# Three changes to the order of work: split weights scheduled step by step, four context places, lent PSUM banks

**Profiler page.** One profiled execution on the slowest core, in us unless ns is written; L12 is line 12 of the kernel. 1 busy time (PEld: TensorE's weight loads), 2 busy tenths in 40 slices (PEclk: granted clock), 3 DMA queues, 4 the chain that ended last, 5 costly groups with the idle time before them and its releaser, 6 DMA issues.

```text
span 3315.3 us, 37040 instructions
## 1 busy us (share of the span) xinstructions
PE 2979.5 (90%) x14360; PEld 2265.9 (68%) x14360; DVE 1800.8 (54%) x3488; ACT 1221.7 (37%) x2713; POOL 708.3 (21%) x308
## 2 busy tenths in 40 slices
PE   7877899897988599999989999798999998999979
PEld 4532344343344288888878889687888887888868
DVE  0123978769697244554555465454465455455444
ACT  1111232232323234443444444344354444444333
POOL 0012644524453102111101111021111210211101
PEclk9987799898999799999999999799999999999989
DMA  4310002011012101101101101131110100101111
GB/s 170 149 46 35 13 26 87 13 46 44 26 38 76 51 13 39 39 26 52 39 14 52 36 32 36 43 113 46 39 39 26 52 26 26 52 26 39 39 39 62
DMA packets 29630, 154.64 MB, mean 47 GB/s; under 512 B 5312, under 2 KB 10432, under 8 KB 13968
## 3 DMA queue, kind: packets, MB, share of 16 engines
q1 hardware_dynamic: 29456, 152.27, 13.2%
HBM read 150.29 MB, written 1.84 MB: 46 GB/s over the span
## 4 chain that ended last, share of the span: by engine, by line
PE 70%; DVE 15%; ACT 8%; issue 3%; DMA 2%; POOL 1%; SPq 0%; ACTq 0%; DVEq 0%; POOLq 0%
PE ps L959 12%; PE ps L1053 11%; PE ps L1165 5%; PE ps L1166 5%; PE ps L1167 5%; PE ps L1184 4%; PE ps L1182 4%; PE ps L1183 4%; PE ps L1219 3%; ACT w_hi L1261 3%; PE ps L972 3%; PE ps L1093 2%; DVE scratch L1834 2%; DVE buf L1747 2%; PE ps L1206 2%
## 5 line engine op out<-in xcount | busy, mean ns | idle before, releaser
L870 POOL TENSOR_TENSOR w_lo<-raw,w_hi 128x2048 fp32r<-128x2048 f32 (+1 forms) x80 | 331.7, 4146 | 1895.8 <-ACT w_hi L1261 1895.8
L1182 PE MATMUL ps<-ctx_hi,w_hi 128*128 128x376 f32 x1024 | 349.9, 342 | 3.3 <-DVE q_lo L1591 2.6
L1183 PE MATMUL ps<-ctx_lo,w_hi 128*128 128x376 f32 x1024 | 345.8, 338 | 0.0
L1184 PE MATMUL ps<-ctx_hi,w_lo 128*128 128x376 f32 x1024 | 345.4, 337 | 0.0
L1880 POOL TENSOR_TENSOR buf<-buf,r 128x896 f32<-128x896 f32 x128 | 276.2, 2163 | 237.0 <-DVE buf L1747 195.3
L1165 PE MATMUL ps<-w_hi,ctx_hi 128*128 128x512 f32 (+1 forms) x768 | 308.8, 402 | 8.7 <-DVE ctx_lo L870 4.9
L1166 PE MATMUL ps<-w_lo,ctx_hi 128*128 128x512 f32 (+1 forms) x768 | 304.7, 397 | 0.0
L1167 PE MATMUL ps<-w_hi,ctx_lo 128*128 128x512 f32 (+1 forms) x768 | 303.7, 395 | 0.0
L1532 ACT ACTIVATE scratch<-ps,soft 112x376 f32<-112x376 f32 x256 | 147.1, 574 | 406.3 <-DVE soft L1830 406.2
L1747 DVE TENSOR_TENSOR_SCAN buf<-w,ps 128x448 f32<-128x448 f32 x256 | 268.9, 1073 | 18.4 <-PE ps L1132 8.4
L1219 PE MATMUL ps<-pt,v_hi 128*128 128x224 f32 (+1 forms) x768 | 221.4, 323 | 63.1 <-DVE pt L870 63.1
(11 more groups left out here) (228 smaller groups left out, 6186.9 us busy)
## 6 DMA issues: line engine op xcount, KB each, us to landing
raw<-weights SPq DMA_DIRECT2D x80, 1024.0 KB, 4.8
plain<-weights SPq DMA_DIRECT2D x40, 1024.0 KB, 4.8
r<-ctxT SPq DMA_DIRECT2D x5, 752.0 KB, 6.1
r<-ctx_tok SPq DMA_DIRECT2D x4, 768.0 KB, 7.1
row_raw<-ctxT SPq DMA_DIRECT2D x16, 188.0 KB, 2.5
k<-ctxT SPq DMA_DIRECT2D x3, 752.0 KB, 9.7
w<-ctxT SPq DMA_DIRECT2D x3, 752.0 KB, 12.4
x<-xT SPq DMA_DIRECT2D x2, 896.0 KB, 12.4
```

The costliest lines, as they stand in the source:

```text
L870: return e.tensor_tensor(dst, src, hi.bitcast(F32), ALU.subtract)
L1182: e.matmul(ps[:, bank, 0:SP], hi, ctx_pair[0][:, bb, ct, :], start=ct == 0, stop=False)
L1183: e.matmul(ps[:, bank, 0:SP], hi, ctx_pair[1][:, bb, ct, :], start=False, stop=False)
L1184: m = e.matmul(ps[:, bank, 0:SP], lo, ctx_pair[0][:, bb, ct, :], start=False, stop=ct == CT - 1)
```

**Starting point.**

- time, median of 3 runs: 3319.87 us (3318.05 to 3320.55)
- time of the profiled execution: 3317.11 us
- its span in the profile: 3315.3 us
- PE (TensorE matmul) busy: 2979.5 us (90%)
- DVE (VectorE) busy: 1800.8 us (54%)
- ACT (ScalarE) busy: 1221.7 us (37%)
- POOL (GpSimd) busy: 708.3 us (21%)
- chain of waits, share by engine: PE 70%; DVE 15%; ACT 8%; issue 3%; DMA 2%

**Task.**

```python
# attention 0
q = jnp.einsum('blh,oh->blo', h_english, w_q)
k = jnp.einsum('bsh,oh->bso', h_lojban, w_k)
v = jnp.einsum('bsh,oh->bso', h_lojban, w_v)
probs = jax.nn.softmax(jnp.einsum('blh,bsh->bls', q, k) / jnp.sqrt(jnp.float32(h)), axis=-1)
context = jnp.einsum('bls,bsh->blh', probs, v)
x = h_english + alpha * jnp.einsum('blh,oh->blo', context, w_o)

# recurrent layer, twice
xa = _ln(x, ln1_w, ln1_b)
sx = jnp.concatenate([state[:, i0 + 1][:, None], xa[:, :-1]], axis=1) - xa
xxx = xa + sx * maa_x
t = jnp.tanh(xxx @ maa_w1).reshape(B, L, 5, -1)
m = jnp.einsum('blfd,fdc->blfc', t, maa_w2)      # xw, xk, xv, xr, xg = xa + sx * (maa + m)
...
w = jnp.exp(-jnp.exp(time_decay + jnp.tanh(xw @ decay_w1) @ decay_w2))
# r, k, v, g are 512 x 512 products of xr, xk, xv, xg
def step(s, inp):
    k_l, v_l, w_l, r_l = inp
    a = k_l[..., :, None] * v_l[..., None, :]
    out = jnp.einsum('bhs,bhst->bht', r_l, faaaa * a + s)
    return (a + w_l[..., None] * s, out)
_, outs = jax.lax.scan(step, s0, seq)
x = x + (group_norm(outs) * g) @ Wo.T
xc = _ln(x, ln2_w, ln2_b)                        # then xk2, xr2 by the same shift
x = x + jax.nn.sigmoid(xr2 @ fWr.T) * (jnp.square(jax.nn.relu(xk2 @ fWk.T)) @ fWv.T)

# late block: two attentions of 16 heads (K = 128, a bias row added to keys and values), MLP 512-2048-512
x = res + _cross_attention(_layer_norm(x, ...), ctx, ...)
x = x + jax.nn.gelu(h @ w_fc1 + b_fc1, approximate=False) @ w_fc2 + b_fc2
```

**Change tried.** Three parts. (1) The first three split weights become four scheduled pieces each: the copy on ScalarE, two subtraction pieces (the VectorE one has nothing to do for these weights) and the load of the next on the DMA queue. (2) `vs[0]` and `vs[1]` serve as a fourth place for contexts in attention 0. (3) The scheduler may lend banks 0 to 5 to other products before the first scan work and after the last scan work of each bank; the estimates of many durations are set anew. The functions that issue instructions keep what they do.

```diff
-        made = chain([work("PE", 3.2, "r_product", tag, co, after=[w, *inputs, *after], bank=True) for co in range(CT)])
+        made = chain([work("PE", 3.05, "r_product", tag, co, after=[w, *inputs, *after], bank=True) for co in range(CT)])
...
-                    m = work("PE", 0.45, "r_mix", *at, name, ct, after=[*tanh, *after], bank=True)
-                    d = work("DVE", 0.62, "r_mixed", *at, name, ct, of=m)
+                    m = work("PE", 0.76, "r_mix", *at, name, ct, after=[*tanh, *after], bank=True)
+                    d = work("DVE", 0.68, "r_mixed", *at, name, ct, of=m)
...
     for n in range(PLAIN, PLAIN + NW):
-        before = [work("ACT", 2.0, "weights", n, after=before)]
+        hi = work("ACT", 3.4, "w_hi", n, after=before)
+        low = [work("DVE", 2.6, "w_lo_second", n, after=[hi]), work("POOL", 4.5, "w_lo_first", n, after=[hi])]
+        before = [work("SP", 6.0, "w_load", n, after=low)]
     return works
+SCAN_FILLS = ("r_spread", "r_gather", "r_centre", "r_dev", "r_widey")
+def scan_banks(w):
+
+    name = w.piece[0]
+    if name in ("r_spread", "r_kv", "r_start", "r_scan"):
+        return 2 * (w.piece[1] % 2), 2 * (w.piece[1] % 2) + 1
+    if name in ("r_gather", "r_y"):
+        return (4,)
+    return (5,) if name in ("r_centre", "r_centred", "r_dev", "r_stdy", "r_widey", "r_gated") else ()
...
-    owner = {bank: None for bank in SIDE_BANKS}
+    owner = {bank: None for bank in (*SIDE_BANKS, *SCAN_BANKS)}
+    held = {bank: [w for w in works if bank in scan_banks(w)] for bank in SCAN_BANKS}
+    todo = {bank: sum(w.piece[0] in SCAN_FILLS for w in held[bank]) for bank in SCAN_BANKS}
+    begun = {bank: False for bank in SCAN_BANKS}
...
+    def side_bank(bank):
+
+        if begun.get(bank):
+            if todo[bank] or any(w.end is None for w in held[bank]):
+                return None
+            return max([w.end + hop for w in held[bank]] + [bank_free(bank) or 0.0]) if bank_free(bank) is not None else None
+        return bank_free(bank)
+
     while ready:
         begins = []
         for w in ready:
-            at = max([free[w.engine]] + [a.end + (hop if a.engine != w.engine else 0.05) for a in w.after])
+            at = max([free[w.engine]] + [a.end + (0.05 if a.engine == w.engine else after_product if a.engine == "PE" else hop) for a in w.after])
             bank = None
             if w.needs_bank:
-                open_banks = [(bank_free(b), b) for b in SIDE_BANKS if bank_free(b) is not None]
+                open_banks = [(side_bank(b), b) for b in owner if side_bank(b) is not None]
...
     def attention_0(hf):
         fetch(2)
-        for bb in range(3):
+        for bb in range(HB):
             do("ctx0_load", hf, bb)
...
-                if step - 2 + 3 < HB:
-                    do("ctx0_load", hf, step - 2 + 3)
...
-        keyT = [flat(a[:, :, :])[:, 0:CT * SP].rearrange("p (a b) -> p a b", a=CT) for a in (rs[0], ks[0], ws[0])]
-        tok = [flat(a[:, :, :])[:, 0:3 * D].rearrange("p (a b) -> p a b", a=3) for a in (rs[1], ks[1], ws[1])]
+        keyT = [flat(a[:, :, :])[:, 0:CT * SP].rearrange("p (a b) -> p a b", a=CT) for a in (rs[0], ks[0], ws[0], vs[0])]
+        tok = [flat(a[:, :, :])[:, 0:3 * D].rearrange("p (a b) -> p a b", a=3) for a in (rs[1], ks[1], ws[1], vs[1])]
...
             def ctx0_load(hf, bb):
-                i = bb % 3
-                if bb >= 3:
-                    q.wait_ge(*WEIGH0.at(hf, bb - 3))
-                elif hf:
-                    q.wait_ge(*WEIGH0.at(hf - 1, bb + 3 if bb + 3 < HB else bb))
-                e.dma_start(keyT[i], ctxT[hf * HB + bb]).then_inc(*CTX0[i].mark(hf, bb, "key"))
-                e.dma_start(tok[i], ctx_tok[hf * HB + bb]).then_inc(*CTX0[i].mark(hf, bb, "tok"))
+                if hf:
+                    q.wait_ge(*WEIGH0.at(hf - 1, bb))
+                e.dma_start(keyT[bb], ctxT[hf * HB + bb]).then_inc(*CTX0[bb].mark(hf, bb, "key"))
+                e.dma_start(tok[bb], ctx_tok[hf * HB + bb]).then_inc(*CTX0[bb].mark(hf, bb, "tok"))
...
+            does["w_load"] = weights
```

More of the change, by code:

```diff
@@ L183 @@
 SIDE_BANKS = (6, 7)
+SCAN_BANKS = (0, 1, 2, 3, 4, 5)
 NBUF = 6
@@ L220, in norm @@
         free = xa_readers.get(NORM_ORDER[before - 1], []) if before else own_done[-1:] if tag == FIRST_L3 else []
-        mean = work("PE", 3.1, "r_mean", tag, after=x_ready, bank=True)
+        mean = work("PE", 3.05, "r_mean", tag, after=x_ready, bank=True)
         cen = chain([work("DVE", 0.62, "r_cen", tag, ct, after=free, of=mean) for ct in range(CT)])
-        sq = chain([work("ACT", 0.6, "r_sq", tag, ct, after=[cen[ct]]) for ct in range(CT)])
+        sq = chain([work("ACT", 0.57, "r_sq", tag, ct, after=[cen[ct]]) for ct in range(CT)])
         var = work("PE", 0.8, "r_var", tag, after=sq, bank=True)
@@ L228, in norm @@
         normed = chain([work("DVE", 0.62, "r_normed", tag, ct, of=wide) for ct in range(CT)])
-        aff = chain([work("ACT", 0.6, "r_aff", tag, ct, after=[normed[ct]]) for ct in range(CT)])
+        aff = chain([work("ACT", 0.76, "r_aff", tag, ct, after=[normed[ct]]) for ct in range(CT)])
         if tag == FIRST_L3:
@@ L233, in norm @@
         state = work("ACT", 0.3, "r_state", tag, after=free)
-        return chain([work("DVE", 0.6, "r_shift", tag, ct, after=[aff[ct], state]) for ct in range(CT)])
+        return chain([work("DVE", 0.67, "r_shift", tag, ct, after=[aff[ct], state]) for ct in range(CT)])
     def projections(n):
@@ L239, in projections @@
         sx = norm(("ln1", *at), x_set.get(hf, []))
-        xxx = chain([work("DVE", 0.65, "r_xxx", *at, ct, after=[sx[ct], *own_done[-1:]]) for ct in range(CT)])
+        xxx = chain([work("DVE", 0.9, "r_xxx", *at, ct, after=[sx[ct], *own_done[-1:]]) for ct in range(CT)])
         small = work("SP", 4.0, "small_load", layer, after=[mix_done[layer - 1, 1]] if layer else []) if hf == 0 else None
@@ L268, in projections @@
         v = chain([work("ACT", 1.6, "r_take", ("R", *at, "v"), co, after=k[-1:], of=v_product[co]) for co in range(CT)])
-        v_low = chain([work("DVE", 1.1, "r_vlo", ("R", *at, "v"), co, after=[v[co]], of=v_product[co]) for co in range(CT)])
+        v_low = chain([work("DVE", 1.24, "r_vlo", ("R", *at, "v"), co, after=[v[co]], of=v_product[co]) for co in range(CT)])
         r = linear(("R", *at, "r"), added["r"], v[-1])
@@ L274, in projections @@
         mix_done[at] = added["g"][-1]
-        own = chain([work("DVE", 0.65, "r_own_value", *at, ct, after=[k[-1], r[-1], decay[-1], added["g"][-1]]) for ct in range(CT)])
+        own = chain([work("DVE", 1.1, "r_own_value", *at, ct, after=[k[-1], r[-1], decay[-1], added["g"][-1]]) for ct in range(CT)])
         summed = chain([work("PE", 0.8, "r_own", *at, ct, after=[own[ct]], bank=True) for ct in range(CT)])
@@ L288, in scans @@
             spread = work("PE", 0.45, "r_spread", G, after=[made["v_low"][ct], *([scanned[G - 2]] if G >= 2 else [])])
-            begin = work("ACT", 0.3, "r_start", G, after=[spread])
-            kv = work("DVE", 1.06, "r_kv", G, after=[begin, made["k"][-1], *scanned[-1:]])
+            begin = work("ACT", 0.18, "r_start", G, after=[spread])
+            kv = work("DVE", 1.08, "r_kv", G, after=[begin, made["k"][-1], *scanned[-1:]])
             buf = (G - NBUF) // 2
@@ L310, in scans @@
                 before.append(gated)
-                gn = work("ACT", 0.6, "r_gn", n, ct, after=[gated])
-                made.setdefault("y", []).append(work("POOL", 1.1, "r_gate", n, ct, after=[gn, made["g"][-1]]))
+                gn = work("ACT", 0.75, "r_gn", n, ct, after=[gated])
+                made.setdefault("y", []).append(work("POOL", 1.18, "r_gate", n, ct, after=[gn, made["g"][-1]]))
     def outputs(n, made):
@@ L319, in outputs @@
         sx = norm(("ln2", *at), added)
-        fk = chain([work("DVE", 0.65, "r_ffn", *at, "fk", ct, after=[sx[ct]]) for ct in range(CT)])
-        fr = chain([work("DVE", 0.65, "r_ffn", *at, "fr", ct, after=[sx[ct], fk[-1]]) for ct in range(CT)])
+        fk = chain([work("DVE", 0.9, "r_ffn", *at, "fk", ct, after=[sx[ct]]) for ct in range(CT)])
+        fr = chain([work("DVE", 0.9, "r_ffn", *at, "fr", ct, after=[sx[ct], fk[-1]]) for ct in range(CT)])
         xa_readers["ln2", layer, hf] = fr[-1:]
@@ L327, in outputs @@
         fv = linear(("R", *at, "fv"), kk, rr[-1])
-        x_set[hf] = chain([work("DVE", 1.25, "r_fv", ("R", *at, "fv"), co, after=rr[-1:], of=fv[co]) for co in range(CT)])
+        x_set[hf] = chain([work("DVE", 1.6, "r_fv", ("R", *at, "fv"), co, after=rr[-1:], of=fv[co]) for co in range(CT)])
     made = {0: projections(0), 1: projections(1)}
@@ L344, in recurrent_works @@
     for n in range(PLAIN, PLAIN + NW):
-        before = [work("ACT", 2.0, "weights", n, after=before)]
-    return works
+        hi = work("ACT", 3.4, "w_hi", n, after=before)
+        low = [work("DVE", 2.6, "w_lo_second", n, after=[hi]), work("POOL", 4.5, "w_lo_first", n, after=[hi])]
```

(32 more changed lines are left out.)

**Predicted.** The prediction took the kernel, where the change acts, as bound by three kinds of wait on the path to the end, not TensorE's work. Gains of 14 + 22 + 24 = 60 us, less 3, gave 3263 us, between 3238 and 3290.

**Outcome.** Change in run time: -2.4%.

The changed kernel took 3239.52 us (median of 4 runs, 3237.59 to 3241.76) beside 3320.21 us of the kernel before; the ratio is 0.9758 (95% interval 0.9741 to 0.9775), 80.7 us less. The profiled execution took 3238.39 us with a span of 3236.6 us.

The account below looks back on a forecast made before the run.

Parts of the forecast that it names:

- Lent banks: Mixing before the first scan: six idle banks remove some twenty 0.78 us waits (16 us) and some low clock, 22 us.
- some of the low clock: Mixing before the first scan: part of the time lost at granted clock 0.71 returns, within the 22 us.
- what the scans absorb: VectorE-bound scans absorb part of the gains; 3 us taken off the sum.
- The first context attention: Attention 0: a fourth context place ends waits of 6.37 and 6.04 us and slow score products, 14 us gained.
- The split weights: Last normalisation: copies scheduled singly fall into gaps, the 22.30 us wait becomes about 1.5; 21 us, plus 3 of clock.
- 3 us of clock: Last normalisation: beyond the 21 us of wait, 3 us from clock; the variance product was read as at half speed.
- The new durations: Recurrent stage: the other new durations only reorder it; given nothing, but 10 us either way.
- The way to the other side: Scans: new order delays their VectorE chain 12 to 15 us per half layer, four times; 3330 us, slower 0.03.

**Why the prediction was right or wrong.**

The prediction was 3263 us, in a range of 3238 to 3290 us, with 0.95 for faster; measured were 3239.5 us. Direction and range held, at the low edge: 60 us had been summed up and 3 taken off, and 80.7 us came.

**The main cause of the outcome, the largest of its four parts, is the lending of the idle PSUM banks, and there the freedom of the mixing products.** With all products confined to two banks again, and all else as in the changed kernel, the time rises from 3239.5 to 3274.4 us, 34.9 of the 80.7 us. The other parts, each taken back alone, cost 20.3 us (three context places again), 16.6 us (the split weights as three pieces again) and 11.9 us (the old durations). With the banks lent to the mixing products alone it is 3228.0 us, with banks lent to the decay products alone 3270.0 us. Before, the mix products went out in pairs of matmuls, eight of the fifteen pairs in the stretch up to the first scan behind a wait of 0.78 us for one of two banks, and TensorE's granted clock was 0.75 there; with lent banks the first eight pairs go out in one run of 5.59 us, and the clock of the stretch is 0.84.

*Lent banks: the mechanism was right, the size wrong.* The step was: some twenty waits of 0.78 us (16 us) and some of the low clock, 22 us together, and 3 off for what the scans absorb. Over the stretch up to the first scan TensorE's idle time fell by 22.6 us (32.1 to 9.5), and its busy time for nearly the same number of matmuls by 19.8 us (86.8 to 67.0): 42.4 us. Both terms were too small. The trace of the kernel before has, in this stretch, 14 waits of 0.78 to 0.87 us that the mixing on VectorE ended, 11.1 us, and not some twenty. The sum left out four waits of 1.5 to 2.3 us, 8.5 us together, that ended when VectorE had made the low part of v; the lending takes them away as well, and with all products confined to two banks they are back. The busy time was the term mis-sized most, about 6 us for 19.8. Not all of that is clock: 58 matmuls of 448 columns ran at the slower level before and 26 after, and back to back one starts every 0.75 us at the slower level and every 0.38 at the faster, so 32 fewer are worth about 12 us by this estimate. Part of the rest is that small products which stood alone now overlap, as the first eight mix pairs do: 5.59 us, where 8.08 would be eight times the 1.01 us of a pair alone at the faster level. What was given back was larger too: without lending the scans took 736.4 us, with it 749.0 us. That both terms could be large was to be read ahead of time in the row by window: TensorE busy 73% of the time at a granted clock of 0.71. The Trainium skill ("TensorE: Matmul & The Clock Gate", What's actually happening) says that the default clock is the throttled one, and that activity releases it; this stretch agrees, with the granted clock rising from 0.75 to 0.84 as the idle share fell from 27% to 12%. So in this stretch the waits taken away counted for more than their own length.

*The first context attention: right, and cautious.* The step was that a fourth place for contexts ends a wait in each half: 14 us for two waits of 6.37 and 6.04 us and two slow score products, with one or two microseconds kept for 1.5 MB more to load. Nothing of those was lost: the recurrent stage begins 15.9 us earlier, and with three places put back the time rose by 20.3 us, of which 16 to 17 us lie ahead of the late block.

*The split weights: mechanism right, size too large.* The step was that the squares of the last normalisation stand behind the third of three weight copies on ScalarE, each of which waits for a load, and that the copies, once scheduled one by one, fall into gaps: 21 us, and 3 us of clock. With the old pieces put back the time rose by 16.6 us. The wait of 22.30 us did become 1.32 us, as foreseen, but the scheduled copies fell into the same normalisation: one copy of 1.89 us stands between two of its pieces on ScalarE, and GpSimd's subtraction stretches one VectorE subtraction from 0.62 to 4.38 us. TensorE then waits 11.80 us for the next product instead of 7.40 us. The overlap was the step that failed: the copies did not fall into gaps that cost nothing, and 4.4 us of the gain went there. The 3 us of clock came only in small part. The product that spreads the inverse deviation takes 1.15 us instead of 2.05. The variance product, read as running at half speed for its 2.00 us, still takes 1.99 us: its length is set by four squares of ScalarE, one for each eight of its matmuls, although single matmuls of it are shorter now (0.28 for 0.39 us). And the product behind the wait of 11.80 us takes 14.86 us, where it took 14.20 behind 7.40 us and the next ones take 12.19.

*The new durations: the step gave them nothing, with 10 us either way.* Put back alone, the old ones cost 11.9 us, which is what this term should have been; in the traces some 7 us of it lie behind the last scan.

*The number held in part by luck.* Lending was worth 34.9 us where the sum had 22 less 3, the durations 11.9 us where it had nothing, and the context places 16 to 20 us where it had 14; only the split weights gave less, 16.6 us for 24. The time stands 1.5 us inside the lower bound of 3238 us. Had the split weights given their 24 us, it would have been about 3232 us, outside the range.

*The way to the other side*, an order that delays the scans by 12 to 15 us in each of four half layers (48 to 60 us, which beside gains of 57 us would give at most some 3323 us and not the 3330 us named), did not happen as a whole; a part of it did, in the 12.6 us that the scans lose with lent banks. That the banks lent to mixing alone are 11.5 us faster than lent to all says that the list scheduler's order is not the best one. Why a freer choice gives a worse order was not tried further and stays open; that work is put off behind the first scan is shown only for the decay products, and lending to the large products alone was not run.

**What to carry to other kernels.**

In a stage in which several engines share the work, the first use of the resource that seems to gate it is a poor mark: measure to the end of the stage, as a scan that begins 22 us earlier was worth 4.5 us. Where TensorE waits often and shortly for banks, count the idle time and the stretched busy time of the whole stretch, and free those products first that are small and many. When a multi-step job (load, copy, subtract) shares in-order engines with a critical chain, give each step its own place in the order, and keep its GpSimd step away from the VectorE work of that chain.

**What the runs showed of the hardware.**

In this trace a VectorE subtraction with both inputs in SBUF waited for a GpSimd subtraction that had begun: `sx<-xa` began 0.61 us after GpSimd's subtraction (4.50 us, to 1034.86 us) and ended at 1035.35 us, 0.49 us behind it; its next run took 0.62 us. VectorE work that read one input from PSUM was not held. This timeline of the kernel after shows four such subtractions in 2.21 us, about 0.55 us each, the first three of them wholly beside the GpSimd instruction that ran from 1018.46 to 1022.98 us:

```profile
1018.46 4.52 POOL L906 TENSOR_TENSOR w_lo<-raw,w_hi 128x2048 fp32r<-128x2048 f32 x1 [13.70 <-ACT w_hi L1297]
1021.24 2.21 DVE L1704 TENSOR_TENSOR xa<-x,ps 128x448 f32<-128x448 f32 x4 [2.38 <-PE ps L1096]
```

The Trainium skill ("SBUF — State Buffer", Who interferes with whom) states that VectorE and GpSimd share a pair of ports under an exclusive lock, and that a VectorE instruction with two SBUF inputs contends with a GpSimd instruction that reads SBUF, while one with at most one such input, outside the 2-port modes, does not. Both cases agree with these rows.
